# Cross attention: scaling of the probabilities and masking of the keys on POOL, the first sequence's turned probabilities copied by ACT

### Which function is being tuned?

```python
def cross(src, tgt, src_mask, tgt_mask, ...):        # 8 heads of 16, width 128, context width 256
    src_trans = (src @ W_src.T + b_src) * src_mask[:, :, None]
    tgt_trans = (tgt @ W_tgt.T + b_tgt) * tgt_mask[:, :, None]
    k, v = split(src_trans); q = tgt_trans           # by heads
    scores = einsum('bthd,bshd->bhts', q, k) / sqrt(16)
    scores = where(src_mask[:, None, None, :] == 0, -inf, scores)
    attn = softmax(scores)
    upd = einsum('bhts,bshd->bthd', attn, v)
    return concat([tgt, upd], 2) @ W_out.T + b_out
...
x = x + tanh(g_xattn[0]) * cross(ctx, layernorm(x), mask, mask, ...)
x = x + tanh(g_ffn[0]) * stack(layernorm(x), ...)    # six layers
```

### What was edited?

POOL multiplies the probabilities by the reciprocals and adds the negative table to the keys. DVE keeps the reciprocals. ACT copies the turned probabilities of sequence 0, behind its copy of the context's second half. DVE keeps the copies of sequence 1. POOL's loop over the powers becomes a body that interleaves these works in a fixed order.

```diff
 @block.gpsimd
-            with pool.Fori(0, 2 * NG) as n:
+            def cross_rsqrt(n):
                 pool.wait_ge(x_var, n + 1)
                 pool.tensor_tensor(rstd[:, :], ve[:, :], neghalf[:, 0:GB], ALU.pow).then_inc(x_rstd, 1)
+
+            def mask_k(g, mt):
+                for c in range(2):
+                    pool.wait_ge(M_read[mt.bank(f"k{c}")], mt.after(f"k{c}"))
+                for c in range(2):
+                    ins = pool.tensor_tensor(xk[:, c, :], xk0[:, c, :], negtab[:, ds(g * (GB * T), GB * T)], ALU.add)
+                ins.then_inc(xk_ready, 1)
+
+            def cross_normalise(g, u):
+                pool.wait_ge(x_recip, 4 * g + u + 1)
+                pool.tensor_tensor(xp[:, u % 2, :, :], xp[:, u % 2, :, :],
+                                   xrec[:, u % 2, :].unsqueeze(2).broadcast_to([P, XH, P]), ALU.mult).then_inc(xP_normed, 1)
+
+            def cross_body(g, first=False, last=False):
+                mt = cross_turns(g, first, last)[1]
+                cross_normalise(g, 0)
+                cross_normalise(g, 1)
+                if not first:
+                    cross_rsqrt(2 * g)
+                cross_normalise(g, 2)
+                if not last:
+                    cross_rsqrt(2 * g + 1)
+                    mask_k(g + 1, mt)
+                cross_normalise(g, 3)
+
+            cross_rsqrt(0)
+            mask_k(0, XPRO_M)
+            cross_body(0, first=True)
+            with pool.Fori(1, NG - 1) as g:
+                cross_body(g)
+            cross_body(NG - 1, last=True)
+            cross_rsqrt(2 * NG - 1)
...
 @block.scalar, cross_body
                 cross_exp(g, 1)
                 if not last:
                     copy_T(tt, "c1", ctxT_g[:, 1, :])
+                copy_cross_probs(0, tt)
                 copy_update(0, mt)
...
 @block.vector, take_k
-                for c in range(2):
-                    dve.wait_ge(M_read[mt.bank(f"k{c}")], mt.after(f"k{c}"))
-                    ins = dve.tensor_tensor(xk[:, c, :], xk0[:, c, :], negtab[:, all_rows(g)], ALU.add)
-                ins.then_inc(xk_ready, 1)
...
-            def cross_normalise(g, u):
-
-                n = 4 * g + u + 1
-                dve.wait_ge(xP_done, n)
+            def cross_recip(g, u):
+                dve.wait_ge(xP_done, 4 * g + u + 1)
                 dve.reciprocal(xrec[:, u % 2, :], xsum[:, u % 2, :]).then_inc(x_recip, 1)
-                dve.wait_ge(x_recip, n)
-                dve.tensor_tensor(xp[:, u % 2, :, :], xp[:, u % 2, :, :],
-                                  xrec[:, u % 2, :].unsqueeze(2).broadcast_to([P, XH, P]), ALU.mult).then_inc(xP_normed, 1)
...
 @block.vector, cross_body
-                cross_normalise(g, 0)
+                cross_recip(g, 0)
                 if not first:
                     take_out(g - 1, mt)
-                copy_cross_probs(0, tt)
                 take_xo(g, mt)
-                cross_normalise(g, 1)
+                cross_recip(g, 1)
...
-                cross_normalise(g, 2)
+                cross_recip(g, 2)
...
-                cross_normalise(g, 3)
+                cross_recip(g, 3)
```

### Where does the old version spend its time?

How to read it: one execution, slowest core, us unless ns; L and a number is a source line. 1 busy time by engine, 2 the same in 40 slices (tenths; PEclk the granted TensorE clock), 3 DMA queues, 4 the chain that set the end, 5 groups by cost and what they waited for, 6 DMA issues and landing times.

```text
span 1945.9 us, 79588 instructions
## 1 busy us (share of the span) xinstructions
PE 1731.0 (89%) x29908; PEld 1250.5 (64%) x29908; DVE 1531.5 (79%) x3204; ACT 1537.8 (79%) x5065; POOL 1395.6 (72%) x1094
## 2 busy tenths in 40 slices
PE   4886799999899999899999899999899999899996
PEld 3554566666666666666666666666666666666675
DVE  3775788888688888788888788888688888788893
ACT  2443788888788888788888688888788888788883
POOL 1002878888778788688788688787688787687881
PEclk9796899999899999999999899999899999999998
DMA  5000111012111012111111110111110111110111
GB/s 162 12 1 1 34 35 34 22 33 65 43 32 32 22 33 64 43 32 32 28 42 49 43 38 26 32 43 43 49 37 22 32 45 42 54 32 22 33 35 34
DMA packets 53749, 73.59 MB, mean 38 GB/s; under 512 B 9504, under 2 KB 22970, under 8 KB 53568
## 3 DMA queue, kind: packets, MB, share of 16 engines
q1 hardware_dynamic: 52524, 71.66, 13.4%
q10 hardware_dynamic: 1172, 1.21, 0.2%
HBM read 21.46 MB, written 1.05 MB: 12 GB/s over the span
## 4 chain that ended last, share of the span: by engine, by line
PE 47%; ACT 28%; issue 17%; DVE 5%; POOL 1%; SPq 1%; DMA 1%; DVEq 0%; ACTq 0%; POOLq 0%
PE bank L1457 20%; ACT probs L728 15%; PE bank L1438 8%; PE bank L1540 5%; PE bank L1524 4%; PE bank L1497 4%; PE bank L1579 3%; ACT oT L746 3%; DVE mx L1101 3%; ACT L773 3%; PE bank L1566 3%; ACT sq L701 2%; ACT xp L707 2%; ACT qT L712 1%; DVE uT L1166 1%
## 5 line engine op out<-in xcount | busy, mean ns | idle before, releaser
L1457 PE MATMUL bank<-wqkv,xsT 128*128 128x512 f32 x1152 | 613.5, 622 | 76.0 <-DVE uT L1166 29.2
L728 ACT ACTIVATE probs<-bank,nb,rs 128x64 f32<-128x64 f32 x1536 | 611.3, 440 | 4.3 <-DVE nb L1109 2.4
L522 POOL TENSOR_TENSOR rs<-ss,neghalf 128x8 f32<-128x8 f32 x192 | 316.2, 1647 | 95.8 <-DVE ss L1095 85.9
L510 POOL TENSOR_TENSOR qr<-rope_t,rope_u 128x512 f32<-128x512 f32 x192 | 250.6, 1305 | 174.9 <-ACT sq L701 174.9
L728 ACT ACTIVATION_READ_ACCUMULATOR probs<-bank,nb,rs 128x1 f32 x1536 | 371.5, 242 | 0.0
L701 ACT ACTIVATE sq<-bank 128x512 f32<-128x512 f32 x384 | 234.4, 610 | 106.6 <-DVE rope_u L1083 105.7
L534 POOL TENSOR_TENSOR rs<-ss,neghalf 128x8 f32<-128x8 f32 x192 | 316.3, 1648 | 0.0
L1081 DVE TENSOR_TENSOR rope_t<-bank,tabs 128x512 f32<-128x512 f32 x384 | 262.5, 684 | 68.1 <-PE bank L1457 68.1
L1457 PEld LDWEIGHTS bank<-wqkv,xsT 128*128 128x128 f32 x1152 | 178.8, 192 | 185.5 <-issue 108.0
L1092 DVE TENSOR_REDUCE ss<-sq 128x16 f32<-128x1024 f32 x192 | 233.6, 1217 | 65.6 <-ACT sq L701 62.1
L517 POOL TENSOR_TENSOR k<-rope_t,rope_u 128x512 f32<-128x512 f32 x192 | 249.2, 1298 | 35.7 <-ACT sq L701 35.4
(11 more groups left out here) (153 smaller groups left out, 3189.2 us busy)
## 6 DMA issues: line engine op xcount, KB each, us to landing
xpT<-xp SPq DMA_DIRECT2D x384, 128.0 KB, 2.4
wqkv<-in_L_ffn_Wqkv SPq DMA_DIRECT2D x36, 256.0 KB, 2.8
wo<-in_L_ffn_Wo SPq DMA_DIRECT2D x24, 128.0 KB
ctx_g<-in_ctx SPq DMA_DIRECT2D x4, 512.0 KB, 5.5
w<-in_L_ffn_W SPq DMA_DIRECT2D x6, 341.0 KB, 2.9
mask_r<-in_mask_BxS_fk ACTq DMA_DIRECT2D x1, 1024.0 KB
out<-x SPq DMA_DIRECT2D x4, 256.0 KB, 3.5
w<-in_L_ffn_W SPq DMA_DIRECT2D x6, 128.0 KB
```

Source lines behind the costliest of these rows:

```text
L510: pool.tensor_tensor(qr[:, g, :], tc_[:, 0, :], uc[:, 0, :], ALU.add).then_inc(summed, 1)
L522: pool.tensor_tensor(rs[:, par, g, 1, :], ss[:, g, 1, :], neghalf[:, :], ALU.pow).then_inc(k_norm, 1)
L728: ins = act.activation(probs[:, g, p, s, :], bank_s[s][:, c:c + SLOTS], ACT.Exp, bias=nb[:, g, p, s:s + 1], scale=rs[:, par, g, 0, h:h + 1 ...
L1457: pe.matmul(bank_a[b][:, :], xsT[:, d % 2, :], rhs, start=True, stop=True).then_inc(A_filled[b], 1)
```

### How fast was the old version?

| what | value |
|---|---|
| median of 3 runs | 1943.83 us |
| the profiled execution's own time / its span | 1947.68 us / 1945.9 us |
| PE busy | 1731.0 us (89%) |
| DVE busy | 1531.5 us (79%) |
| ACT busy | 1537.8 us (79%) |
| POOL busy | 1395.6 us (72%) |
| mean granted TensorE clock | 0.964 |

### Faster or slower?

Run time went up by 0.56%.

The changed kernel took 1955.0 us (median of 6 runs, 1953.32 to 1960.35) against 1945.7 us for the kernel before (6 runs, 1939.99 to 1948.41): a ratio of 1.0056, 95% interval 1.0040 to 1.0072. The two profiled executions, 1947.68 and 1953.40 us, are 5.7 us apart, so the profiles can show that much of the loss and no more.

The account below looks back on a forecast made before the run. The prediction took POOL's chain in the second half of each cross attention round as the bound; 3 x 0.5 + 0.9 - 0.7 gave about +2 us on 1943.8, so 1946 us, range 1941 to 1953.

Parts of the forecast that it names:

- The change acts only in the cross attention: Whole kernel: only the cross attention, about 130 us ahead of the stack in four rounds of some 32 us, is affected.
- The loss is 2 us: Cross attention: 0.5 us later in each of three rounds, 0.9 in the last, less 0.7 at the opening.
- The forecast opening on DVE: Opening of the cross attention: it saves perhaps 0.7 us on DVE.
- The relieved DVE gains nothing in the first half of a round: First half of a round: DVE does not set the pace; its earlier work only waits for ACT's context copy and PE.
- In the second half the path moves to POOL: Second half of a round: POOL's chain takes 8.1 us, to 135.7, ending 0.5 us later in each of three rounds.
- The strongest way to a slower result: Second half of a round: PE's longer pauses lower its granted clock, some 3 us a round, giving 1955 us.
- the forecast 12 us: Cross attention: PE's lowered granted clock costs some 3 us a round, over four rounds.
- ACT's two new copies fit ahead of the path: First half of a round: ACT's new copies of sequence 0 fit ahead of sequence 3's maximum on DVE, at 124.93.

Follow-up runs that it names:

- ACT's part alone: The kernel before with only the copy of sequence 0's turned probabilities moved from DVE to ACT; 1951.29 us against 1945.8, ratio 1.0031.

### Why was the prediction wrong?

The prediction said that the change acts only in the cross attention, ahead of the stack, and summed only that stage: about 2 us more, 1946 us, range 1941 to 1953. The kernel took 1955.0 us against 1945.7, 9.3 us more (ratio 1.0056, interval 1.0040 to 1.0072).

- **The change acts only in the cross attention: this step failed.** The main cause of the outcome lies in the six layers behind it, whose code is untouched. The change makes ACT's program 6 instructions longer ahead of the layers' loop, and at its new place each iteration of the loop starts its first copy 0.16 us after its wait is met, not 0.06 (called the seam below). This is on the chain of waits in each iteration: the period of an iteration went from 35.13 to 35.25 us, and 41 iterations took 6.1 us more in the profile. With only 6 instructions of waits that were already met added to ACT in the kernel before, and no work moved, the seam went to 0.14 us, the period to 35.23 us, 41 iterations took 5.3 us more, and the kernel took 1949.69 us against 1945.8. With all the work moved and 58 such instructions added, the seam was 0.06 us again, and the kernel took 1947.41 us against 1945.8.

- **The loss is 2 us: near the price of the work alone, which is a third of the whole.** Three kernels with all the moved work and 58, 64 and 26 instructions of met waits added, all without the longer seam, lay 1.6, 3.7 and 3.3 us above the kernel before, 2.9 in the mean. The changed kernel lay 9.3 above it, so its place costs it some 6.4 us; the fastest of its six executions, 1953.32 us, lies above the slowest of the thirty of those three kernels, 1952.22. The 6 instructions alone cost 3.9 us by the medians (the ratio is 1.0013, or 2.5 us, and its interval, 1.0002 to 1.0025, allows 0.4 to 4.9), so some 2.5 us by the medians of the changed kernel's loss are not accounted for by the two causes added up; the intervals, 7.8 to 14 us for the changed kernel, leave room for that, and no cause of it is shown. In the profile the ramp between the cross attention and the steady layers is 2.0 us longer, which may be part of it; no run takes that apart. The forecast opening on DVE, 0.7 us shorter, did not come: from PE's first key product to the first scores it took about 5.4 us before and after.

- **The relieved DVE gains nothing in the first half of a round: right.** PE's second turn of sequence 0 waited for ACT's copy of the context, at 113.17, and the maximum of sequence 3 on DVE sat idle 1.77 us for PE before it started at 121.17.

- **In the second half the path moves to POOL: right, with a chain of scaling, power, mask and scaling of 9.1 us where 8.1 was forecast.** A scaling of 1024 elements took 1.90 us (forecast 2.1) and the mask 2.50 (2.6). The waits inside the chain were put at 0.3 us and came to 1.8. POOL waited 1.16 us for the keys, as PE's key product took 5.01 us at a mean granted clock of 0.73 and not 3.70 at 1.00; in the kernel with 58 added instructions it took 3.70 again, and that wait was 0.43 us. And POOL waited 0.53 us for DVE's reciprocal, which stood behind the four products of the norm: beside POOL's mask these took 3.12 us and not 1.11. The third round grew by 1.6 us (31.8 to 33.4) where 0.5 was forecast, and the last by 1.5 (35.0 to 36.5) where 0.9 was; the first two together were 1.4 us shorter.

- **The strongest way to a slower result was that pauses lower PE's clock, some 3 us a round, at 1955 us: the time came, the reason did not.** The lower clock did lengthen one key product by 1.3 us. But the cross attention as a whole, from its first scores to its last power, took 138.0 us against 136.4 in the profiles. Three kernels with the same cross attention and another place of ACT's loop took 135.5, 135.4 and 139.1 us there. Round by round these four go with the clock: the third took 31.4 us at a mean granted clock of 0.95 (twice), 32.6 at 0.90, and 33.4 at 0.85 in the changed kernel. So the clock goes with some 2 us of a round from one profile to the next, but the kernel with 139.1 us there took 1948.51 us, and the forecast 12 us did not come.

- **ACT's two new copies fit ahead of the path: right where they stand, and yet they matter.** With ACT's part alone, which moves nothing to POOL, the kernel took 1951.29 us against 1945.8, with the 0.14 us seam and 136.8 us for the cross attention (136.4 before). In the main their price was not their time but the 6 instructions.

### What carries over to other kernels?

A few instructions added ahead of a loop move the loop in its engine's program. Here that changed the seam of ACT's loop by 0.1 us, and over 43 iterations this cost as much as the moved work or more: 3.9 us where nothing else was changed, against 2.9 us for the work alone. So compare first the period of the untouched loops before and after: if that moved, repeat the change with a few met waits ahead of the loop, before anything is concluded about the work itself. And price the stage that changed by its own length, since the total mixes both, but from several profiles and with the granted clock beside it: the same stage took 135.4 to 139.1 us here in single executions.

### What did the runs show of the hardware that was not expected?

**A delay that depends on the place of a loop.** The step between ACT's wait, once it was met, and the next instruction was 0.06 or 0.07 us in five of the eight kernels and 0.14 to 0.16 in three, in which ACT's loop lay 6 instructions further than in the kernel before, with the same instructions in the loop. In those three it was that long in the loop alone (0.34 in its first iteration), and 0.06 or 0.07 us in the iterations written out ahead of the loop and behind it. The Trainium skill, "Runtime: NRT & Kernel Launch", section "Instruction fetch mechanics", says that a taken branch out of the fetched window has to fetch the target by DMA before it goes on. The profile lists two queues of instructions, with 35 and 18 packets over the whole execution, the same before and after. That is no more packets with the delay than without it, so a delay of this size comes without such a fetch; what it is made of stays open.

**DVE is held while POOL reads.** These rows of the changed kernel's timeline show DVE's update of x and POOL's scaling beside it:

```profile
109.67 1.90 POOL L515 TENSOR_TENSOR xp<-xp,xrec 128x1024 f32<-128x1024 f32 x1 [9.99 <-DVE xrec L1005]
...
110.36 1.75 DVE L1021 SCALAR_TENSOR_TENSOR x<-xo,th,x 128x512 f32 x1 [0.17 <-DVE xo L1018]
...
127.78 3.12 DVE L949 TENSOR_SCALAR xn_g<-x,mv,rstd 128x128 f32 x4
...
130.82 0.19 DVE L1005 RECIPROCAL xrec<-xsum 128x8 f32<-128x8 f32 x1
```

Before, with POOL idle, the same update took 0.75 us and the four products of the norm 1.11 us. After, the update ends at 112.11, 0.54 us behind POOL's scaling (111.57), and the four products at 130.90, 0.33 us behind the mask (130.57). Two reductions from PSUM at 115.81, which ran in part beside POOL's power (115.09 to 116.11), kept their 1.29 us. The Trainium skill, "SBUF — State Buffer", section "Who interferes with whom", says that a DVE instruction with two inputs in SBUF contends with a GpSimd instruction that reads SBUF, and that a DVE instruction in a mode that uses both ports contends with GpSimd, where whoever issues first has the shared ports for its whole instruction. The trace agrees: the update has two such inputs and took 1.75 us in place of 0.75. Which mode the four products ran in, no row shows. Moving work to POOL can so hand a part of it back to DVE as waiting. The held products were not without a price: the last reciprocal stands behind them, and POOL's last scaling of the round waited 0.53 us for it.
